# Summing squares over 32 partitions on VectorE, then over the rest with one one-pass matmul of 64 columns

### Which function is being tuned?

```python
h   = einsum('bct,bcd->bdt', x, w[subjects]) + b[subjects][:, :, None]
mean = h.mean(-1);  var = ((h - mean) ** 2).mean(-1)        # over 1024
xn  = (h - mean) * rsqrt(var + 1e-5) * ln_weight + ln_bias
out = x + einsum('bsk,ok->bso', xn, sign(weight)) * max(abs(weight)) * gamma + beta
```

### What does the change do?

VectorE reduces sq in blocks of 32 by 32 that are turned on the way, so that the sum runs over the 32 partitions of a block: sq_turn has 32 columns. The result is split into an fp32r copy and its rest (64 columns). TensorE multiplies these with a constant 128 x 128 matrix of zeros and ones as fp32r weights, which adds the four groups of 32 partitions. VectorE's variance instruction now masks the 64 columns and sums them. The constants are made at the start, from the identity matrix.

```diff
-                nc.tensor.matmul(var_ps[:, par:par + 1], sq_part[:, par, :], ones[:, :],
+                nc.tensor.matmul(var_ps[:, par * 2 * T // Q:(par + 1) * 2 * T // Q], fold[:],
+                                 sq_split[:, par, :, :].rearrange("p a n -> p (a n)"),
                                  start=True, stop=True).then_inc(var_done, 1)
...
             def sum_chunks(b, par, steady):
                 dve.wait_ge(squared, b + 1)
+                nc.vector.tensor_reduce(sq_turn[:], sq[:].rearrange("p (n d) -> p n d", d=Q),
+                                        AX.X, ALU.add, apply_transpose=True).then_inc(sq_turned, 1)
+                dve.wait_ge(sq_turned, b + 1)
                 if steady:
                     dve.wait_ge(var_done, b - 1)
-                nc.vector.tensor_reduce(sq_part[:, par, :], sq[:].rearrange("p (k d) -> p d k", k=K),
-                                        AX.X, ALU.add).then_inc(sq_part_done, 1)
+                nc.vector.tensor_copy(sq_split[:, par, 0, :], sq_turn[:]).then_inc(sq_high, 1)
+                dve.wait_ge(sq_high, b + 1)
+                nc.vector.tensor_tensor(sq_split[:, par, 1, :], sq_turn[:],
+                                        sq_split[:, par, 0, :].bitcast(f32), ALU.subtract)\
+                  .then_inc(sq_split_done, 1)
...
-                nc.vector.tensor_scalar(var_eps[:, par:par + 1], var_ps[:, par:par + 1], 1.0 / T, EPS,
-                                        ALU.mult, ALU.add).then_inc(var_eps_done, 1)
+                nc.vector.scalar_tensor_tensor(var_own[:], var_ps[:, par * 2 * T // Q:(par + 1) * 2 * T // Q],
+                                               T * EPS / (2 * K), own_mean[:], ALU.add, ALU.mult,
+                                               accum_out=var_eps[:, par:par + 1])\
+                  .then_inc(var_eps_done, 1)
...
-            nc.vector.memset(ones[:], 1.0).then_inc(ones_made, 1)
+            dve.wait_ge(const_made, 3)
+            nc.vector.tensor_reduce(fold_row[:], ident[:].rearrange("p (q d) -> p d q", d=Q), AX.X, ALU.add)\
+              .then_inc(fold_made, 1)
+            nc.vector.tensor_reduce(own_row[:], ident[:].rearrange("p (q d) -> p q d", d=Q), AX.X, ALU.add)\
+              .then_inc(fold_made, 1)
+            dve.wait_ge(fold_made, 1)
+            nc.vector.tensor_copy(fold[:].rearrange("p (q d) -> p q d", d=Q),
+                                  fold_row[:].rearrange("p (a d) -> p a d", a=1).broadcast_to([P, P // Q, Q]))\
+              .then_inc(fold_made, 1)
+            dve.wait_ge(fold_made, 2)
+            nc.vector.tensor_scalar(own_mean[:].rearrange("p (n q) -> p n q", q=P // Q),
+                                    own_row[:].rearrange("p (a q) -> p a q", a=1)
+                                    .broadcast_to([P, 2 * K, P // Q]), 1.0 / T, None, ALU.mult)\
+              .then_inc(fold_made, 1)
```

More of the change, by code:

```diff
@@ L41 @@
 HALF = 512
+Q = 32
 EPS = 1e-5
@@ L69, in adaln_ffn @@
         subj_id = sb("subj_id", [1, B], mybir.dt.int32)
-        ones = sb("ones", [P, 1])
+        fold = sb("fold", [P, P], f32r)
+        fold_row = sb("fold_row", [P, Q])
+        own_mean = sb("own_mean", [P, 2 * T // Q])
+        own_row = sb("own_row", [P, P // Q])
         ident = sb("ident", [P, P], bf16)
@@ L88, in adaln_ffn @@
         sq = sb("sq", [P, T])
-        sq_part = sb("sq_part", [P, 2, C])
+        sq_turn = sb("sq_turn", [P, T // Q])
+        sq_split = sb("sq_split", [P, 2, 2, T // Q], f32r)
+        var_own = sb("var_own", [P, 2 * T // Q])
         var_eps = sb("var_eps", [P, 2])
@@ L115, in adaln_ffn @@
         const_made = sem("const_made")
-        ones_made = sem("ones_made")
+        fold_made = sem("fold_made")
         signed = sem("signed")
@@ L133, in adaln_ffn @@
         lo_done = sem("lo_done")
-        sq_part_done = sem("sq_part_done")
+        sq_turned = sem("sq_turned")
+        sq_high = sem("sq_high")
+        sq_split_done = sem("sq_split_done")
         var_done = sem("var_done")
@@ L228, in scale_and_square @@
                 if not first:
-                    act.wait_ge(sq_part_done, b)
+                    act.wait_ge(sq_turned, b)
                 nc.scalar.activation(sq[:], h[:, par, :], ACT.Square).then_inc(squared, 1)
@@ L275, in sum_squares @@
             def sum_squares(b, par, first=False):
-                pe.wait_ge(sq_part_done, b + 1)
+                pe.wait_ge(sq_split_done, b + 1)
                 if not first:
                     pe.wait_ge(var_eps_done, b)
-                nc.tensor.matmul(var_ps[:, par:par + 1], sq_part[:, par, :], ones[:, :],
+                nc.tensor.matmul(var_ps[:, par * 2 * T // Q:(par + 1) * 2 * T // Q], fold[:],
+                                 sq_split[:, par, :, :].rearrange("p a n -> p (a n)"),
                                  start=True, stop=True).then_inc(var_done, 1)
@@ L327, in _ @@
             large_product(-1, 1, False, with_projection_of_0=True)
-            pe.wait_ge(ones_made, 1)
+            pe.wait_ge(fold_made, 3)
             def window(i, u, steady):
@@ L473, in _ @@
               .then_inc(shift_step, 1)
+            dve.wait_ge(fold_made, 4)
             variance(0, 0, False)
```

### What did one profiled run look like?

How to read it: one execution, slowest core, us unless ns; L and a number is a source line. 1 busy time by engine, 2 the same in 40 slices (tenths; PEclk the granted TensorE clock), 3 DMA queues, 4 the chain that set the end, 5 groups by cost and what they waited for, 6 DMA issues and landing times.

```text
span 1226.7 us, 20776 instructions
## 1 busy us (share of the span) xinstructions
PE 1209.4 (99%) x6496; PEld 1039.6 (85%) x6497; DVE 1033.5 (84%) x924; ACT 902.4 (74%) x1802; POOL 186.0 (15%) x136
## 2 busy tenths in 40 slices
PE   6999999999999999999999999999999999999998
PEld 5888888888888888888888888888888888888886
DVE  7888888888888888888888888888888888888887
ACT  6677777777777777777777777777777777777773
POOL 0111111111111111111111111111111111111111
PEclk9999999999999999999999999999999999999999
DMA  7123322322332332233233223223323322332331
GB/s 274 69 104 119 120 103 106 132 104 103 124 115 103 114 125 103 103 131 108 103 120 120 103 108 131 103 103 126 114 103 116 123 103 103 128 112 103 122 119 69
DMA packets 41724, 140.67 MB, mean 115 GB/s; under 512 B 6385, under 2 KB 7410, under 8 KB 41714
## 3 DMA queue, kind: packets, MB, share of 16 engines
q1 hardware_dynamic: 39632, 140.53, 32.5%
q10 hardware_dynamic: 2082, 0.01, 0.1%
HBM read 73.41 MB, written 67.11 MB: 115 GB/s over the span
## 4 chain that ended last, share of the span: by engine, by line
PE 95%; DVE 2%; DMA 1%; issue 1%; ACT 1%; SPq 0%; DVEq 0%; POOL 0%; ACTq 0%
PE big_ps L299 75%; PE h_ps L270 18%; PE var_ps L280 1%; DMA bias_dev<-in_fside_8xS 1%; DVE h L378 0%; ACT hw L222 0%; SPq L162 0%; DVE sq_part L402 0%; ACT hi L214 0%; DVE lo L394 0%; DVE w_max L429 0%; DVE xs L386 0%; DVEq L373 0%; DVE bias_dev L445 0%; DVE scaled L468 0%
## 5 line engine op out<-in xcount | busy, mean ns | idle before, releaser
L299 PE MATMUL big_ps<-signT,hi 128*128 128x512 f32 x2064 | 650.2, 396 | 2.1 <-DVE signT L416 2.1
L299 PE MATMUL big_ps<-signT,lo 128*128 128x512 f32 x2064 | 640.0, 391 | 0.0
L299 PEld LDWEIGHTS big_ps<-signT,lo 128*128 128x128 f32 x2064 | 387.7, 188 | 82.8
L299 PEld LDWEIGHTS big_ps<-signT,hi 128*128 128x128 f32 x2064 | 378.3, 188 | 76.1 <-DVE signT L416 2.3
L222 ACT ACTIVATE hw<-h,lnw_t 128x128 f32<-128x128 f32 x1024 | 314.3, 389 | 134.4 <-DVE h L378 134.4
L541 POOL TENSOR_TENSOR rstd<-var_eps,neg_half 128x1 f32<-128x1 f32 x128 | 184.9, 1445 | 998.4 <-DVE var_eps L410 991.6
L394 DVE TENSOR_TENSOR lo<-hw,hi 128x1024 fp32r<-128x1024 f32 x129 | 158.1, 1226 | 161.1 <-ACT hi L214 161.1
L270 PEld LDWEIGHTS h_ps<-subj_w,xc 128*128 128x128 f32 x2048 | 249.0, 192 | 9.9
L402 DVE TENSOR_REDUCE sq_part<-sq 128x128 f32<-128x1024 f32 x128 | 254.1, 1985 | 0.0
L199 ACT ACTIVATE x_copy<-xs 128x1024 f32<-128x1024 f32 x128 | 135.4, 1058 | 155.7 <-DMA xs<-in_x 155.7
L270 PE MATMUL h_ps<-subj_w,xc 128*128 x2048 | 249.6, 275 | 0.0
(11 more groups left out here) (27 smaller groups left out, 72.5 us busy)
## 6 DMA issues: line engine op xcount, KB each, us to landing
xs<-in_x SPq DMA_DIRECT2D x128, 512.0 KB, 3.8
out<-ys SPq DMA_DIRECT2D x127, 512.0 KB, 2.9
w_rows<-in_L_ffn_weight SPq DMA_DIRECT2D x8, 512.0 KB, 7.7
subj_w<-in_L_cond_weights SPq DMA_DIRECT2D x1, 512.0 KB, 12.4
bias_dev<-in_fside_8xS SPq DMA_DIRECT2D x1, 512.0 KB, 13.2
out_gain<-in_L_ffn_gamma SPq DMA_DIRECT2D x1, 512.0 KB, 8.8
out_shift<-in_L_ffn_beta SPq DMA_DIRECT2D x1, 512.0 KB, 9.6
out<-ys SPq DMA_DIRECT2D x2, 256.0 KB, 2.0
```

Source lines behind the costliest of these rows:

```text
L299: return nc.tensor.matmul(big_ps[:, par, o:o + HALF], part[:, par, k * P:(k + 1) * P], signT[:, k, o:o + HALF], start=(k == 0 and part is hi),
```

### How fast was the old version?

| | before |
|---|---|
| median of 3 runs | 1230.78 us (1230.27 to 1230.95) |
| span of the profiled execution | 1226.7 us |
| busy share of TensorE, its weight loads, VectorE, ScalarE | 99%, 85%, 84%, 74% |
| chain that ended last: TensorE | 95% (large product 75%, projection 18%, sum of squares 1%) |
| VectorE, mean of one: bias add, lo, scaling of the product | 1.22, 1.23, 1.27 us |
| ScalarE, mean of one: hw (one of 8 in a row takes 389 ns; the 8 take 2.46 us), hi | 2.46, 1.06 us |
| idle time before lo on VectorE, waiting for hi | 161.1 us, 126 times |

### What happened to the run time?

New time over old: 1.0027, so close to no change.

| | before | after |
|---|---|---|
| median of 9 runs each | 1230.78 us (1229.09 to 1231.56) | 1234.21 us (1231.88 to 1235.09) |
| ratio to before | | 1.0027, 95% interval 1.0017 to 1.0036 |
| the profiled execution, its time | | 1234.21 us |
| span of the profiled execution | 1226.7 us | 1232.2 us |
| busy share of TensorE, its weight loads, VectorE, ScalarE | 99%, 85%, 84%, 74% | 99%, 84%, 81%, 73% |

The kernel became slower by 0.27%, 3.4 us.

The account below looks back on a forecast made before the run. The prediction took TensorE to bound the kernel, before at 1230.78 us; 128 x 0.12 = 15 us less in the sum of squares gave 1215 us, range 1207 to 1227.

Parts of the forecast that it names:

- TensorE bounds the kernel: Whole kernel: TensorE carries 95% of the chain that ended last and is busy in 99% of the span.
- the half that belongs to one load: TensorE's sum of squares, 0.23 us a batch: cost goes by the loads, so one of two goes, saving about 0.12 us.
- The loop of VectorE and ScalarE through h: Second bound, bias add to next bias add: pieces total 9.23 us, falling to 8.9 us with the new VectorE sum.
- the new sum with its copy and subtraction: On VectorE: block-turning sum near 1.3 us, copy and subtraction about 0.15 us apiece, 1.6 us replacing 1.99 us.
- The feared case: VectorE's block-turning at half rate: 2.0 us plus 0.35 us, loop 9.6 us, setting the pace, ending near 1270 us.
- The longer variance instruction: On VectorE: the claim that it fits in the wait for the high part; no size given.
- The sum has no other term: Whole forecast: only the sum of squares' saving, 128 x 0.12 = 15 us, was counted in the 9.30 us batch.

### Why was the prediction wrong?

The change did make the kernel faster where it acts, and by the size predicted. It also moved the weights of the large product, hi and lo, by nothing more than the order of the declarations, and that cost slightly more than the gain. That the two nearly cancel is chance. The prediction did leave room for a slower kernel, but by a slow sum on VectorE and near 1270 us; that did not happen. **The main cause of the measured +3.4 us is the new address of hi and lo relative to the signs: the large product's 32 matmuls take 7.52 us instead of 7.38 us a window.** The proof runs both ways. With all old tiles put back at their old addresses and every new instruction kept, the changed kernel took 1215.90 us; with nothing but an unused gap of 896 bytes, the kernel before took 1248.28 us.

The steps of the prediction, one by one:

- *TensorE bounds the kernel.* Right. Its share of the chain was 95% before and 96% after, and each 0.1 us of a window shows in the time: 128 windows x 0.14 us of slower product is 17.9 us, and 1234.21 - 1215.90 = 18.3 us were measured.
- *Of the 0.23 us of the sum of squares, the half that belongs to one load stays; 128 x 0.12 = 15 us go.* The size came out. From its load to the product's first load it takes 0.11 us now. With the addresses restored the window fell from 9.31 to 9.19 us and the time by 1231.01 - 1215.90 = 15.1 us. Loads and matmuls of the sum both fell from two to one, so that the cost goes by the loads is not shown by itself.
- *The loop of VectorE and ScalarE through h is close behind, at 9.23 us of work, and must not grow; the new sum with its copy and subtraction takes 1.6 us instead of 1.99 us.* Right, though 9.23 - 1.99 + 1.6 gives 8.8 us for the loop and not the 8.9 us written: 1.24 us for the block-turning sum, 1.67 us from its start to the end of the subtraction. VectorE now waits 0.47 us for the projection at the bias add, and its total wait there rose from 5.0 to 45.7 us. The feared case, block-turning at half the reduction's rate, did not occur. The longer variance instruction (218 ns, and 83 ns to read out its sum, for 153 ns) fits, as expected: VectorE still waits 151.0 us for hi. The constants are done at 2.6 us, before VectorE's first load has come (5.8 us).
- *The sum has no other term.* This is the step that failed. "Half of 0.23 us stays and about 0.12 us goes, all on the path" took the other 9 us of the window as given: the same matmuls, on the same tiles, with the same shapes. The tiles were the same by name, but the new constants, declared ahead of them, pushed hi and lo from 160896 to 161792, while the signs stayed at 16512. The product lost 0.14 us in each window and the sum came out at 0.14 - 0.12 = 0.02 us x 128, about 3 us on the wrong side. The change held the new declarations with their sizes, in lines that the diff above leaves out; no operation of the product changed, and the prediction gave no reason for why its time should stay.

Two readings of the traces point to the cause before any other run. The large product's piece of the chain had grown (7.41 to 7.52 us) although its instructions had not changed. And its first execution, before any changed instruction of the loop had run, was already slower (6.39 us instead of 6.28 us for the 28 matmuls behind the first projection, at a granted clock of 1.00 in both). That cleared the new sum and the new matmul of suspicion and left what is settled before the kernel starts.

What the runs show and what they leave open: with 128 bytes in front of hi in the changed kernel it took 1215.61 us; with the signs shifted by 384 bytes more and hi with them, so at the same distance, 1216.14 us; with hi 256 bytes further from the signs than that, 1213.80 us; with hi 128 bytes further, 1233.93 us. So what is left of the distance when it is divided by 256 decides between the two paces; two such rests were tried, 0 (fast) and 128 (slow). hi and lo lie 8192 bytes apart and were always moved together. The tiles behind them (sq and its successors) moved along, but the first product is slow from its first matmuls after the projection, at 24.1 us, while ScalarE writes sq for the first time at 29.3 us. That a weight load of hi or lo and the stream of the signs, which overlap in the trace, get in each other's way when they are read is a likely reading; no run separates the two reads, and why each seventh matmul is the longest stays open.

The Trainium skill, in "SBUF — State Buffer", section "Who interferes with whom", gives TensorE two independent read ports, one for the moving operand and one for the weights, and states: "PE and ACT never wait on anyone." This kernel's traces give the same matmuls 7.38 or 7.52 us by the distance of those two operands. By these two statements the distance should make no difference; the measurement decides, though it does not say which read is held up.

### What carries over to other kernels?

A change that declares a tile also moves every tile declared after it, and the time of untouched instructions can change with that: after any change, compare the untouched groups of the bottleneck engine as well, and look at their first execution, before the new code has run. To measure a change by itself, put new tiles behind all old ones, or run the old kernel with a gap of the same size; here this was the difference between +0.3% and -1.2%. Where long streams of fp32r matmuls set the pace, try a few gaps between the weights' tile and the moving operand's tile: here 128 bytes were worth 18 us of 1234 us.

### What did the runs show of the hardware?

- The pace of fp32r matmuls of 128 x 512, each with its own weights, at the full granted clock: 227 ns in the five kernels where the weights' distance from the moving operand is a multiple of 256 bytes, about 232 ns with each seventh at 241 ns in the three where it is 128 bytes off.
- VectorE's block-turning reduction sums 32 partitions of 1024 fp32 columns in 1.24 us, about the 1.21 us of a plain contiguous reduction of as many elements, and well below the 1.99 us of the strided one that it replaced.
- A one-pass fp32r matmul of 64 columns between two streams held TensorE for 0.11 us from its load to the next one, half of the 0.23 us of the two-load fp32 matmul of a single column.
